# Reordering TensorE's slot in a linear-attention and mixture-of-experts layer: output projection first, value projection late

### What is the reference?

```python
# 16 sequences x 512 tokens x 256 features, float32; 16 heads of 16
Q, K, V = X @ Wq, X @ Wk, X @ Wv             # per head
W = cumsum(einsum('blhd,blhe->blhde', K, V), axis=1)
Y = einsum('blhd,blhde->blhe', Q, W)          # causal linear attention
x = layernorm(X + Y @ Wo)
# 8 groups of 1024 (two sequences); top 2 of 8 experts, 128 places per group and expert
probs = softmax(x @ w_router)
dispatch, combine = routing(probs)            # place by cumulative count
h = gelu(expert_in @ wi)                      # 256 -> 1024
x = layernorm(x + combine(h @ wo))            # 1024 -> 256
```

### Which lines change?

In slot n the output projection of tile n-1 is issued first, ahead of the keys of tile n+2. Queries come before values, and in odd slots the keys are transposed before the values are projected. The output projection no longer waits for the copy of the values of tile n+2; it waits for that of tile n+1, made in the slot before. The values of tile n+2 now wait for the residual of tile n-1 instead of tile n-2, since both use `bV`. ScalarE copies in the new order. VectorE's order stays.

```diff
 # ScalarE, in of_group
                     if left > 2:
                         k_out(n + 2, (t + 2) % TPS)
-                        v_out(n + 2, p if t < 2 else 1 - p, (t + 2) % TPS)
                         if t % 2 == 0:
                             q_out(half + 1, (t + 2) // 2 % 2)
-                        kt_out(n + 2)
+                            v_out(n + 2, p if t < 2 else 1 - p, (t + 2) % TPS)
+                            kt_out(n + 2)
+                        else:
+                            kt_out(n + 2)
+                            v_out(n + 2, p if t < 2 else 1 - p, (t + 2) % TPS)
...
 # TensorE
         def new_values(n):
-            if n > 3:
-                pe.wait_ge(resid, n - 3)
+            if n > 2:
+                pe.wait_ge(resid, n - 2)
             elif n > 0:
                 pe.wait_ge(v_done, n)
...
         def slot(n):
             if n + 3 < TILES and n % 2 == 1:
                 pe.wait_ge(q_done, (n + 3) // 2)
                 turn_x(n + 3)
+            if n > 0:
+                if n + 1 < TILES:
+                    pe.wait_ge(v_done, n + 2)
+                if n == TILES - 1:
+                    pe.wait_ge(s_done, 2 * TILES)
+                    turn_rows(0, 0, 1)
+                if n + 2 >= TILES:
+                    pe.wait_ge(resid, n - 1)
+                project(n - 1)
             if n + 2 < TILES:
...
                 new_keys(n + 2)
-                new_values(n + 2)
                 if n % 2 == 0:
                     queries(n + 2)
-            if n + 2 < TILES:
-                turn_keys(n + 2)
-                pe.wait_ge(v_done, n + 3)
-            if n > 0:
-                if n + 2 >= TILES:
-                    pe.wait_ge(resid, n - 1)
-                if n == TILES - 1:
-                    pe.wait_ge(s_done, 2 * TILES)
-                    turn_rows(0, 0, 1)
-                project(n - 1)
+                    new_values(n + 2)
+                    turn_keys(n + 2)
+                else:
+                    turn_keys(n + 2)
+                    new_values(n + 2)
             if n % TPG == TPS and n > TPG:
                 pe.wait_ge(kt_done, n + 3)
                 places(n // TPG - 1)
```

More of the change, by code:

```diff
@@ L653, in _ @@
         k_out(0, 0)
+        q_out(0, 0)
         v_out(0, 0, 0)
-        q_out(0, 0)
         kt_out(0)
@@ L658, in _ @@
         k_out(1, 1)
+        kt_out(1)
         v_out(1, 0, 1)
-        kt_out(1)
         def of_group(g):
```

### What did one profiled run look like?

How to read it: one execution, slowest core, us unless ns; L and a number is a source line. 1 busy time by engine, 2 the same in 40 slices (tenths; PEclk the granted TensorE clock), 3 DMA queues, 4 the chain that set the end, 5 groups by cost and what they waited for, 6 DMA issues and landing times. The chain is left out here.

```text
span 873.5 us, 22823 instructions
## 1 busy us (share of the span) xinstructions
PE 796.7 (91%) x8976; PEld 699.3 (80%) x8976; DVE 583.3 (67%) x1399; ACT 385.4 (44%) x892; POOL 358.2 (41%) x367
## 2 busy tenths in 40 slices
PE   5999999999999999999878899999999999999920
PEld 5888888887887878888757799989998999999920
DVE  2567878778787886878867455654565456547945
ACT  3444545445454444545324234543454344433335
POOL 3453174462836537174472743332333223232220
PEclk9999999999999999999999989999999999999965
DMA  9922122232312323121511274542335313427299
GB/s 307 349 76 74 51 83 68 96 104 74 103 49 78 97 89 111 49 83 46 200 49 39 85 174 99 147 98 50 86 75 146 77 19 96 118 24 212 26 269 331
DMA packets 86334, 96.23 MB, mean 110 GB/s; under 512 B 7038, under 2 KB 82084, under 8 KB 86256
## 3 DMA queue, kind: packets, MB, share of 16 engines
q1 hardware_dynamic: 70896, 77.74, 27.3%
q0 software_dynamic: 15360, 17.35, 10.7%
HBM read 51.91 MB, written 52.04 MB: 119 GB/s over the span
## 5 line engine op out<-in xcount | busy, mean ns | idle before, releaser
L565 POOL DMA_INDIRECT sums<-y,to x64 | 112.4, 1756 | 229.1 <-ACT y L713 204.0
L1060 DVE TENSOR_TENSOR s_sb<-bS,cmask 128x1024 f32<-128x1024 f32 x128 | 150.3, 1215 | 12.4 <-PE bS L838 11.0
L492 POOL DMA_INDIRECT slots<-x1g,idx_g x128 | 126.1, 985 | 52.2 <-issue 37.4
L705 ACT ACTIVATE hid<-bS 128x512 f32<-128x512 f32 x128 | 76.1, 598 | 100.0 <-PE bS L775 89.6
L773 PE MATMUL bS<-inT_hi,w_lo 128*128 128x512 f32 x256 | 101.6, 397 | 8.9 <-ACT hid L705 6.7
L775 PE MATMUL bS<-inT_hi,w_hi 128*128 128x512 f32 x256 | 101.2, 395 | 0.0
L774 PE MATMUL bS<-inT_lo,w_hi 128*128 128x512 f32 x256 | 101.1, 395 | 0.0
L1243 DVE TENSOR_TENSOR hid_lo<-hid,hid_hi 128x512 fp32r<-128x512 f32 x128 | 89.0, 696 | 4.4
L1223 DVE TENSOR_TENSOR w_lo<-w_raw,w_hi 128x512 fp32r<-128x512 f32 x52 | 34.6, 690 | 69.4 <-ACT w_hi L695 69.4
L1241 DVE CAST hid_hi<-hid 128x512 fp32r<-128x512 f32 x128 | 57.0, 445 | 35.5 <-ACT hid L705 34.3
L838 PE MATMUL bS<-q_exp,kT 32*128 32x256 f32 x1024 | 74.3, 405 | 3.6 <-ACT kT L612 2.9
(11 more groups left out here) (166 smaller groups left out, 2066.5 us busy)
## 6 DMA issues: line engine op xcount, KB each, us to landing
slots<-rows SPq DMA_DIRECT2D x16, 544.0 KB, 9.3
rows<-slots SPq DMA_DIRECT2D x16, 544.0 KB, 5.3
x_sb<-in_L_attn_X SPq DMA_DIRECT2D x16, 512.0 KB, 4.0
w_raw<-in_L_ffn_wi SPq DMA_DIRECT2D x8, 1024.0 KB, 6.8
w_raw<-in_L_ffn_wo SPq DMA_DIRECT2D x8, 1024.0 KB, 5.9
sums<-x1g SPq DMA_DIRECT2D x16, 512.0 KB, 3.5
xin<-in_L_attn_X SPq DMA_DIRECT2D x15, 512.0 KB, 5.0
x<-sums SPq DMA_DIRECT2D x5, 1024.0 KB, 7.0
```

The costliest lines, as they stand in the source:

```text
L492: pool.indirect_dma_start(slots, bass.IndirectOffsetOnAxis(ap=idx_g[:, j:j + 1], axis=0), x1g[:, half * TPS + t, :], None, bounds_check=la ...
L565: pool.indirect_dma_start(sums, bass.IndirectOffsetOnAxis(ap=to[k % 2][:, j:j + 1], axis=0), y[k % 2][:, j, :], None, compute_op=ALU.add). ...
L705: act.activation(hid[f % 2][:, :], bH[f % 2], ACT.Gelu_apprx_tanh).then_inc(gelu_done, 1)
L1060: dve.tensor_tensor(s_sb[r % 2][:, 2 * half:2 * half + 2, :, :, :].rearrange("p i h j q -> p (i h j) q"), bS[half][:, :, :].rearrange("p i ...
```

### What were the times without the change?

| what | us |
|---|---|
| median of 3 runs (range) | 877.26 (874.51 to 878.57) |
| the profiled execution, time / span | 875.24 / 873.5 |
| TensorE matmul busy | 796.7 (91%) |
| VectorE busy | 583.3 (67%) |
| ScalarE busy | 385.4 (44%) |
| from 40 to 440 us: TensorE / VectorE / ScalarE busy | 385.06 / 315.33 / 193.63 |
| granted TensorE clock from 40 to 440 us | 1.00 |
| ScalarE's copies of the values, one tile (`v_pad`; then `x_sb`, 8 columns) | 0.38; 0.17 |

### What did the forecast say?

TensorE was taken to pace the attention. Losses of some 0.6 us per pair of slots over 31 pairs made 19 us, cut to 13 for VectorE's head start, giving 890 us, range 868 to 905.

### Did it help?

Run time went up by 2.8%.

The kernel after the change takes 900.66 us (900.15 to 901.97), against 876.43 us before (medians of four runs each): the ratio is 1.0278, with a 95% interval of 1.025 to 1.0306, so 24 us are lost. The profiled execution took 900.74 us, with a span of 899.0 us.

A forecast was written before the change was run, and what follows sets the result against it.

The forecast's parts named there:

- TensorE sets the pace of the attention: Attention half, 40 to 440 us: TensorE busy 385 of 400, VectorE 315; slot gains or losses reach the end in full.
- The removed wait: Odd slots: the output projection no longer waits for ScalarE's last copy of the values, about 0.4 us per odd slot.
- The odd slots were forecast to lose 0.3 us: Odd slots: values wait for the same slot's residual, behind both masking multiplies; attention begins at 231.28 instead of 230.97.
- The even slots were forecast to lose 0.2 us: Even slots: copies of the values, 0.55 us, precede the copy of the transposed keys; some 0.2 us lost.
- about 0.1 us, and more where routing work delays VectorE: Head of even slots: the projection loses its slack on VectorE's operand, about 0.1 us, more where routing delays VectorE.
- the head start that VectorE gets should return a part: Attention slots: VectorE's head start returns part of the 19 us loss, so 13 us was taken.
- the forecast sum: Attention slots: some 0.6 us lost per pair of slots, over 31 pairs, is 19 us.
- The strongest rival: Odd slots: VectorE finishes the residual before the values need it; 0.4 us kept, about 865 us; faster by over 0.5%: 0.18.

### Why the prediction had the direction right and the size too small

The prediction was 890 us, slower by some 13 us, with a range of 868 to 905; the kernel takes 900.66 us, slower by 24.2 (ratio 1.0278, interval 1.025 to 1.0306).

The main cause: with the output projection at the head of the slot, TensorE waits there for its operand `y_lo` (the remainder of the attention's output after its rounding to `yT_hi`), which VectorE makes late. The operand came late before the change too, in the worst slot 2.58 us after the start of the scores, and 2.91 after it; the new order took away the work that hid this. The traces give this wait 2.25 of the 3.87 us that a group of eight slots lost. The larger part, 1.57 us, falls in one slot of the group, the one after the routing's first choice. There VectorE idles 2.6 us for an Exp that ScalarE issues behind the copy of the transposed keys, and ScalarE copies the attention's output only after 1.1 us of writes. When ScalarE issued the Exp right after the copy of the keys, the changed kernel took 894.45 us; with the writes moved behind that copy too, it took 889.61. That is 11.0 of the 24.2 us for two moves that take no work away. The early Exp in the kernel before changed nothing (875.48 against 876.38 us): there TensorE had keys, values and transposes to do before it needed `y_lo`.

Point by point:

- That TensorE sets the pace of the attention, and that what the slots lose reaches the end, was right: the last scores begin 27.5 us later, and the kernel ends 24 us later.
- The removed wait, about 0.4 us per odd slot for ScalarE's copy of the values, did go. It was replaced.
- The odd slots were forecast to lose 0.3 us, because the new values wait for a residual that stands behind both masking multiplies. They lost 0.23 to 0.29 us besides the wait for `y_lo`. But the mechanism was half of it: with the residual moved between the two multiplies, odd slots got back 0.15 to 0.18 us and the kernel 2.3 us (898.38). The other half is the copy of the keys, which the sum left out: without the values between, the transposes follow the keys directly and wait for it, 14.3 us in 30 slots by the list of waits. Keys ahead of the projection, with the residual moved too, brought two of the four odd slots back to their times of before.
- The even slots were forecast to lose 0.2 us to the copies of the values ahead of the transposed keys. Two of four lost 0.35 us that way (one of them at the routing's place counts), and two lost nothing, since the `past` matmuls, some 0.44 us, lie between. The slot that the forecast was read from is one of the two that lost nothing. So the average, 0.17 us, came out about right by luck; the place was not right.
- The step that failed is the pair of terms that nobody priced from a row: "about 0.1 us, and more where routing work delays VectorE" for `y_lo`, and 6 us taken off because "the head start that VectorE gets should return a part". In the slots without the Exp the wait for `y_lo` was at most 0.25 us, 0.15 on the mean of the even slots, near the forecast. In the slot with it, it was 1.57 us, 11 us over seven groups. The head start was real (54.3 us of waiting for the projection are gone), and the slots show no return of it: VectorE spent it on 57.7 us of waiting for `yT_hi` and 18.3 for the Exp (10.5 and 1.9 before). Without the 6 us the forecast sum was 19; the slots lost 29.4, and the 11 us of the one slot in eight account for the difference. A start that is 1.9 us sooner and the 2 us by which the rest of the kernel is shorter give a part back.
- The strongest rival, that the freed VectorE finishes the residual in time and the kernel takes 865 us, is refuted: in the odd slots the values started 0.06 us after the residual ended, slot after slot, so they had to wait for it.

What was in the trace of before, and would have priced it: in the slot behind the Exp the projection came 1.14 us after `y_lo`, and the new order takes away 2.2 us of work between the scores and the projection (the projection started 3.72 us after the scores there; as the first work behind the input transposes it would have started after 1.49). That leaves a wait of about 1.1 us.

The Trainium skill, in "PSUM — Partial Sum Buffer", section "Engine vs sequencer instructions", says that the queues of ScalarE and VectorE are strictly first in, first out. The trace agrees: `y_lo`, whose input was ready at 210.10 us, ran at 211.14, behind the routing operations that waited for the Exp.

What stays open: with both moves on ScalarE 13.2 us of the loss remain by the medians, and 16.1 by the profiled runs (last scores at 445.23 us against 429.17). The traces put about 7 us in the middle of the odd slots, 5 in the copy of the transposed keys and 5 in the other slots' waits for `y_lo`, against the 1.9 that the start gained. The first was tried by runs of its own, and of the last the even slots' part (0.2 us came back in each of two of them with the keys first); the copy of the transposed keys was read from the traces alone.

### What carries over to other kernels?

To move an operation to the head of an in-order engine's slot gives up the time that its operand had to arrive. Before such a move, look up for every kind of slot, the rare ones too, how long before its use the operand is ready, and what in the other engines' queues stands ahead of it; the worst slot here cost as much as all the others' waits of that kind twice over. An engine that gets a head start keeps it only if the next thing in its own queue doesn't wait for another engine.

When two waits end within a few tenths of a microsecond of each other, taking away one shows little. Here moving the residual between the multiplies gave 2.3 us, putting the keys ahead of the projection gave nothing (903.05 us against 900.66), and both together gave 8.1.

### What did the runs show of the hardware?

TensorE's idle time showed the large waits here and hid small ones. From the first scores in the table of slots to the last, its matmuls were busy for 386.6 us before the change and 386.3 after, and its idle time rose from 11.7 to 41.5 us, which is the 29.4 us that the slots lost. But the projections' matmuls last 0.28 us in the profile, which models their ends, and start 0.12 us apart, so a gap of up to some 0.16 us doesn't appear as idle time; behind longer matmuls more is hidden. The old wait of the projection in the odd slots was some 0.39 us (it started 0.53 us after the transposes of the keys, and 0.14 in the even slots); among the waits of the matmuls from 40 to 440 us it stands once, with 0.3 us, and among those of the weight loads 30 times, with 10.2 us in all. The starts of successive groups of instructions gave the account above. The Trainium skill, in "Perfetto Trace Analysis", section "Identifying the Most-Contended Engine", says that the busy share of matmuls isn't a good measure of how close a kernel is to the roofline, because matmuls are pipelined. The trace agrees in that this overlap is what hid the 0.39 us.

Where it waited for its operand from VectorE, the projection started some 0.15 us after that was finished; the transposes started some 0.05 us after the copy from ScalarE. Both held in all the kernels.

Over the first 14 us after the attention the granted clock was 1.00, its upper level (2.4 GHz), in the profile after the change, and 0.88 in that of the kernel before and of the other kernels. At that place matmuls of the experts started 0.23 us apart throughout in the changed kernel, and 0.43 us apart for a part of them in the others, although TensorE had been idle for 2.2 us just ahead of them in the kernel before (2.18) and in the changed one (2.17). That goes with the 2 us that the part behind the attention took less. Nothing here shows what decides it.
